# Two attentions with 16-wide heads: scores from float32r parts, two heads in TensorE's rows, maxima over two banks

## What was changed

The parts of q and k are two float32r values instead of three bfloat16 ones: 48 rows hold three products of a head, and a 49th its maximum. Heads of a group come in two pairs; the second head of a pair sits 64 rows below the first, and two matmuls follow each other, one in each set of rows. One maxima step fills two banks (one for each head), and one VectorE instruction reduces both. The keys-first scores go to three single banks in turn, 512 queries at a time, with one exponential for each bank; a group has two halves of 512 queries. The maxima run 40 pairs ahead of the exponentials. Values are read in place, without a staged copy. The rows of ones are memset before any load of heads. The loops are written out in full.

```diff
-Q_RUNS = [(0, 3), (1, 2), (2, 1)]
-K_RUNS = [(0, 3), (0, 2), (0, 1)]
-ROWS = 6 * HD
-MAX_ROW = ROWS
+HALVES = 2
+SPAN = T // HALVES
+STEPS = HALVES * NT * 2
+PAIRS_OF_MAX = 2 * NT * 2
+SLOTS = 3
+RING = 2
+ST_BANKS = 3
+MAX_ROW = 3 * HD
 EXT = MAX_ROW + 1
+AHEAD = 8
+TURN_STEP = STEPS - AHEAD + 2
+PV_STEP = (7, 8, 9, 10, 12, 14, 16, 18)
+OUT_STEP, TURN_OUT_STEP, FINISH_STEP = 19, 20, 21
...
+    high, low = sb("high", [P, 2, T], F32R), sb("low", [P, 2, T], F32R)
...
-                    nc.scalar.copy(part[0:M, n % 2, 0, :], tile_of(n)).then_inc(s_part, 1)
-                    act.wait_ge(s_lo, 2 * n + 1)
-                    nc.scalar.copy(part[0:M, n % 2, 1, :], rest[0:M, n % 2, :]).then_inc(s_part, 1)
+                        act.wait_ge(s_mm, b_mm + n + 1)
+                    wait_stored(act, n)
+                    nc.scalar.copy(high[0:M, n % 2, :], tile_of(n)).then_inc(s_high, 1)
...
-                    dve.wait_ge(s_part, 2 * n + 1)
-                    nc.vector.tensor_tensor(rest[0:M, n % 2, :], tile_of(n), part[0:M, n % 2, 0, :],
-                                            ALU.subtract).then_inc(s_lo, 1)
-                    dve.wait_ge(s_part, 2 * n + 2)
-                    nc.vector.tensor_tensor(part[0:M, n % 2, 2, :], rest[0:M, n % 2, :], part[0:M, n % 2, 1, :],
-                                            ALU.subtract).then_inc(s_lo, 1)
+                    dve.wait_ge(s_high, b_high + n + 1)
+                    wait_stored(dve, n)
+                    nc.vector.tensor_tensor(low[0:M, n % 2, :], tile_of(n), high[0:M, n % 2, :],
+                                            ALU.subtract).then_inc(s_low, 1)
...
+    q = sb("q", [P, SLOTS, 2, T], F32R)
+    k = sb("k", [P, SLOTS, KP, T], F32R)
+    q_bits, k_bits = q[:].bitcast(F32), k[:].bitcast(F32)
+    prob = sb("prob", [P, 4, GROUP, SPAN])
+    osb = sb("osb", [P, SPAN])
+    mx = sb("mx", [P, 2, 2, 2, NT, 2])
+    mcol = sb("mcol", [P, 4 * NT])
+    mrow = sb("mrow", [4 * NT, P], F32R)
...
+    max_at, turn_at = {}, {}
+    ring = []
+    for at in range(-PAIRS_OF_MAX, TOTAL):
+        n = at + PAIRS_OF_MAX
+        if at >= 0:
+            n = at + PAIRS_OF_MAX + AHEAD
+        todo = list(range(PAIRS_OF_MAX + AHEAD)) if at == -1 else [] if at < 0 else [n]
+        for m in todo:
+            if m < GROUPS * PAIRS_OF_MAX:
+                max_at.setdefault(at, []).append(m)
+                ring.append(("pair", m))
+            if at == -1 and m == PAIRS_OF_MAX + 1:
+                turn_at[0] = m
+                ring.append(("turn", 0))
+        if at >= 0 and at % STEPS == TURN_STEP and at // STEPS + 1 < GROUPS:
+            turn_at[at // STEPS + 1] = at
+            ring.append(("turn", at // STEPS + 1))
+    ring_of = {job: r for r, job in enumerate(ring)}
+    def banks(job):
+        first = ST_BANKS + 2 * (ring_of[job] % RING)
+        return ps[:, first:first + 2, :]
+    def st(at, hf):
+        return ps[:, (2 * at + hf) % ST_BANKS, :]
...
+            def load(g):
+                s, slot = loaded[g % SLOTS][0], g % SLOTS
+                for hf in range(2):
+                    heads = slice(g * GROUP + hf, (g + 1) * GROUP, 2)
+                    sp.dma_start(q_bits[64 * hf:64 * hf + 2 * HD, slot, :, :], q_dram[:, heads, :]).then_inc(s, 16)
+                    sp.dma_start(q_bits[64 * hf + 2 * HD:64 * hf + 3 * HD, slot, :, :], q_dram[0:HD, heads, :]).then_inc(s, 16)
+                    if not OWN_KEYS:
+                        heads = slice(g, g + 1)
+                    sp.dma_start(k_bits[64 * hf:64 * hf + HD, slot, :, :], k_dram[0:HD, heads, :]).then_inc(s, 16)
+                    sp.dma_start(k_bits[64 * hf + HD:64 * hf + 3 * HD, slot, :, :], k_dram[:, heads, :]).then_inc(s, 16)
+            def place_max(g):
+                sp.wait_ge(s_mrow, b_mrow + g + 1)
+                for hf in range(2):
+                    row = 64 * hf + MAX_ROW
+                    sp.dma_start(q_bits[row:row + 1, g % SLOTS, :, :], mrow[2 * NT * hf:2 * NT * hf + 2 * NT, :].bitcast(F32)).then_inc(
+                        placed[g % 2][0], 16)
...
+            sp.wait_ge(s_one, b_one + 2)
...
+            for hf in range(2):
+                nc.gpsimd.memset(k_bits[64 * hf + 32:64 * hf + 64, :, :, :], 1.0).then_inc(s_one, 1)
...
+            def max_pair(m):
+                g, p, qt, c = place(m)
+                slot = g % SLOTS
+                if m % PAIRS_OF_MAX == 0:
+                    s, b = loaded[slot]
+                    pe.wait_ge(s, b + LOADS * (g // SLOTS + 1))
+                wait_bank(pe, ("pair", m))
+                for hf in range(2):
+                    rows = slice(64 * hf, 64 * hf + MAX_ROW)
+                    mm = nc.tensor.matmul(banks(("pair", m))[:, hf, :], q[rows, slot, p, qt * P:(qt + 1) * P],
+                                          k[rows, slot, p % KP, 512 * c:512 * c + 512], start=True, stop=True)
+                mm.then_inc(s_mm, 1)
...
+            def scores(at):
+                g, half, j, p = step_of(at)
+                slot = g % SLOTS
+                if at % STEPS == 0:
+                    s, b = placed[g % 2]
+                    pe.wait_ge(s, b + 32 * (g // 2 + 1))
+                for hf in range(2):
+                    rows = slice(64 * hf, 64 * hf + EXT)
+                    mm = nc.tensor.matmul(st(at, hf), k[rows, slot, p % KP, j * P:(j + 1) * P],
+                                          q[rows, slot, p, SPAN * half:SPAN * half + SPAN], start=True, stop=True)
                 mm.then_inc(s_st, 1)
...
+                pe.wait_ge(s_exp, b_exp + 2 * ((HALVES * g + half) * 2 * NT + 2 * j + 2))
                 for hh in range(GROUP):
-                    mm = nc.tensor.matmul(O[32 * hh:32 * hh + 32, c // 2, cut], vst[:, par, j, kh(hh), :],
-                                          prob[:, (j % 2) * GROUP + hh, 256 * c:256 * c + 256],
-                                          start=j == 0 and c % 2 == 0, stop=j == NT - 1 and c % 2 == 1)
-                if c == 3:
-                    mm.then_inc(s_pv, 1)
-            def o_turn(g):
-                pe.wait_ge(s_oev, g + 1)
-                for t in range(NT):
-                    mm = nc.tensor.transpose(O[:, t // 4, (t % 4) * P:(t % 4 + 1) * P], osb[:, t * P:(t + 1) * P],
-                                             chip.ident[:])
+                    mm = nc.tensor.matmul(O[32 * hh:32 * hh + 32, :], vext[:, j, g * GROUP + hh if OWN_KEYS else g, :],
+                                          prob[:, j % 4, hh, :], start=j == 0, stop=j == NT - 1)
+                mm.then_inc(s_pv, 1)
...
+            scores(0)
+            for at in range(TOTAL):
+                pe.wait_ge(s_exp, b_exp + 2 * at + 1)
+                if at + 1 < TOTAL:
+                    scores(at + 1)
+                for m in max_at.get(at, []):
+                    max_pair(m)
+                n = half_ended(at, TURN_OUT_STEP)
+                if n is not None:
+                    o_turn(n)
+                for job in pv_at.get(at, []):
+                    pv(*job)
+                if turn_at.get(at // STEPS + 1) == at and at % STEPS == TURN_STEP:
+                    max_turn(at // STEPS + 1)
...
+                for hf in range(2):
+                    nc.scalar.activation(prob[:, j % 4, 2 * p + hf, :], st(at, hf), ACT.Exp,
+                                         scale=SCALE).then_inc(s_exp, 1)
...
+            def reduce_pair(m):
+                g, p, qt, c = place(m)
+                dve.wait_ge(s_mm, b_mm + m + 1)
+                nc.vector.tensor_reduce(mx[:, g % 2, :, p, qt, c], banks(("pair", m)), AX.X, ALU.max).then_inc(s_red, 1)
...
+                    nc.vector.tensor_reduce(mcol[:], mx[:, g % 2].rearrange("p a b t c -> p (a b t) c"), AX.X, ALU.max,
+                                            negate=True).then_inc(s_neg, 1)
...
+                rows = f[:, half * (NT // 2):(half + 1) * (NT // 2), g * GROUP * HD:(g + 1) * GROUP * HD]
+                nc.vector.tensor_tensor(rows.rearrange("p t (h e) -> p t h e", e=HD), both[:, :, :, 0:HD],
+                                        rden[:].unsqueeze(3).broadcast_to([P, NT // 2, GROUP, HD]),
+                                        ALU.mult).then_inc(s_out, 1)
```

More of the change, by code:

```diff
@@ L975, in split_qk, with by_heads @@
         ab, tmp = sb("ab", [P, 2, 2, T]), sb("tmp", [P, 2, 2, T])
[L976 to L980, removed]
         s_bias, s_rot, s_res, s_pt = (
             chip.sem(f"{name}_{n}") for n in ("biased", "rotated", "result", "pool_rotated"))
-    s_store = [chip.sem(f"{name}_stored{i}") for i in range(2)]
-    def by_heads(parts):
-        return parts.rearrange("s e h t -> s h e t")
+    res = sb("res", [P, 2, T])
+    high, low = sb("high", [P, 2, T], F32R), sb("low", [P, 2, T], F32R)
+    def by_heads(rows):
+        return rows.rearrange("e h t -> h e t")
     units = []
@@ L1001, in split_qk @@
     tiles = [(u, i) for u, unit in enumerate(units) for i in range(len(unit[2]))]
-    per = 2 if rope else 1
```

(197 more changed lines are left out.)

201 lines of the change are left out of this document (42 added, 159 removed).

## What the kernel has to compute

```python
# L1_attn: 8 key/value heads, biases, rotary embedding
q, k = rope(x @ wq + bq), rope(x @ wk + bk)
k, v = repeat(k, 4), repeat(x @ wv + bv, 4)
out = softmax(q @ k.T / sqrt(16)) @ v
# L2_attn: 32 key/value heads, no bias, and an output product
out = (softmax(q @ k.T / sqrt(16)) @ v) @ w_o.T
```

## Baseline

| | us |
|---|---|
| time, median of 3 (lowest, highest) | 2824.91 (2819.14, 2826.78) |
| profiled execution: time, span | 2823.69, 2821.9 |
| TensorE busy in the whole span | 2376.8 (84%) |
| VectorE, ScalarE busy | 1475.5 (52%), 1247.3 (44%) |
| `attend` of L1_attn: stretch up to the first staged values | 1133 to 1198 |
| `attend` of L1_attn: last stretch | 1595 to 1638 |
| `attend` of L2_attn: stretch up to the first staged values | 1800 to 1877 |
| `attend` of L2_attn: last stretch | 2274 to 2320 |

### One profiled run, no edit

One profiled execution on the slowest core, in us unless ns is written; L12 is line 12 of the kernel. 1 busy time (PEld: TensorE's weight loads), 2 busy tenths in 40 slices (PEclk: granted clock), 3 DMA queues, 4 the chain that ended last, 5 costly groups with the idle time before them and its releaser, 6 DMA issues. The chain is left out here.

```text
span 2821.9 us, 36229 instructions
## 1 busy us (share of the span) xinstructions
PE 2376.8 (84%) x12928; PEld 1296.4 (46%) x12928; DVE 1475.5 (52%) x2491; ACT 1247.3 (44%) x1599; POOL 640.1 (23%) x478
## 2 busy tenths in 40 slices
PE   4979999999997776599999957599989996999657
PEld 3657777777776532223333223233333333444434
DVE  3564545554542545678777554287778723112253
ACT  3536565555653322065656632136655662000331
POOL 1645656565651124000000022100000001001021
PEclk8989999999998887699999968799999998999778
DMA  4861111111103111100000002401021003000001
GB/s 112 247 186 42 41 56 52 56 45 56 52 27 106 42 51 53 49 14 16 15 15 15 1 15 75 113 14 24 23 44 25 1 16 120 0 0 0 17 4 53
DMA packets 76898, 133.98 MB, mean 47 GB/s; under 512 B 29848, under 2 KB 39320, under 8 KB 74480
## 3 DMA queue, kind: packets, MB, share of 16 engines
q1 hardware_dynamic: 76784, 132.35, 15.7%
HBM read 94.44 MB, written 37.62 MB: 47 GB/s over the span
## 5 line engine op out<-in xcount | busy, mean ns | idle before, releaser
L2151 POOL TENSOR_TENSOR l0a_p_low<-yT,l0a_p_high 128x1024 fp32r<-128x1024 f32 (+7 forms) x256 | 386.1, 1536 | 281.9 <-ACT l0a_p_high L2179 281.9
L1432 DVE TENSOR_REDUCE l2a_mx<-ps 128x1 f32<-128x512 f32 x512 | 338.1, 689 | 125.6 <-PE ps L1273 124.2
L1432 DVE TENSOR_REDUCE l1a_mx<-ps 128x1 f32<-128x512 f32 x512 | 336.9, 688 | 112.2 <-PE ps L1273 110.3
L2212 DVE TENSOR_REDUCE l0a_mx<-ps 128x1 f32<-128x512 f32 (+3 forms) x384 | 203.5, 554 | 236.1 <-PE ps L2058 145.7
L1399 ACT ACTIVATE l2a_prob<-ps 128x1024 f32<-128x1024 f32 x256 | 250.5, 1019 | 131.3 <-PE ps L1312 93.7
L1399 ACT ACTIVATE l1a_prob<-ps 128x1024 f32<-128x1024 f32 x256 | 250.6, 1019 | 129.9 <-PE ps L1312 93.7
L173 POOL TENSOR_TENSOR applied<-prepared,neghalf 128x2 f32<-128x2 f32 x64 | 58.4, 913 | 900.0 <-DVE prepared L154 900.0
L1273 PE MATMUL ps<-l1a_k,l1a_q 96*128 96x512 bf16 x512 | 199.0, 398 | 64.6 <-DMA l1a_k<-l1a_k_parts 47.7
L2168 ACT ACTIVATE yT<-ps 128x1024 f32<-128x1024 f32 (+7 forms) x256 | 166.4, 650 | 186.9 <-PE ps L2080 122.9
L1273 PE MATMUL ps<-l2a_k,l2a_q 96*128 96x512 bf16 x512 | 192.0, 389 | 47.2 <-DMA l2a_k<-l2a_k_parts 34.4
L2179 ACT CAST l0a_p_high<-yT 128x1024 fp32r<-128x1024 f32 (+7 forms) x256 | 172.6, 674 | 7.1
(11 more groups left out here) (303 smaller groups left out, 4357.3 us busy)
## 6 DMA issues: line engine op xcount, KB each, us to landing
l0a_q<-l0a_q SPq DMA_DIRECT2D x32, 512.0 KB, 3.3
l0q_woh<-in_l0a_wo SPq DMA_DIRECT2D x16, 512.0 KB, 5.6
l0a_q<-f SPq DMA_DIRECT2D x32, 256.0 KB, 4.7
l0a_q<-l0q_q_pe SPq DMA_DIRECT2D x32, 256.0 KB, 3.6
l0a_recip_rows<-l0a_recip_row SPq DMA_DIRECT2D x32, 256.0 KB, 3.4
l0a_o<-l0a_o_pair SPq DMA_DIRECT2D x16, 512.0 KB, 2.8
yT<-l0a_o SPq DMA_DIRECT2D x16, 512.0 KB, 3.3
l0q_wqnT<-in_l0a_wqnT SPq DMA_DIRECT2D x16, 192.0 KB, 3.5
```

The costliest lines, as they stand in the source:

```text
L1432: nc.vector.tensor_reduce(mx[:, m // NT, m % NT, c:c + 1], MB[c], AX.X, ALU.max).then_inc((s_red0, s_red1)[c], 1)
L2151: nc.gpsimd.tensor_tensor(p_low[:, j % 4, P * j:T], prob[:, j % 4, P * j:T], p_high[:, j % 4, P * j:T], ALU.subtract).then_inc(s_pl, 1)
L2212: nc.vector.tensor_reduce(mx[:, qt, c:c + 1], bank(par, n)[:, 0:width], AX.X, ALU.max).then_inc(s_red, 1)
```

## Forecast, written ahead of the run

VectorE (40 us) and ScalarE (38) were to bound a group instead of TensorE. Groups 208 us, less 24 for starts and 20 for last groups, plus 6 for splitting, save 170 us: 2,660 us, range 2,590 to 2,770.

## On the chip

Run time went down by 2.2%.

The changed kernel takes 2761.24 us (median of 4 runs, 2757.59 to 2762.65) against 2825.0 before (median of 4 runs of the same series): ratio 0.9776, 95% interval 0.9758 to 0.9793. The profiled execution took 2762.35 us with a span of 2760.6; TensorE's mean granted clock fell from 0.927 to 0.903.

A forecast was written before the change was run, and what follows sets the result against it.

The forecast's parts named there:

- A group would fall from 56 to 43 us: Steady state of both attention loops: a four-head group takes 43 us, 13 less, saving 208 us over eight groups in each.
- the two score products: TensorE in the loops: 24.1 and 19.1 us fall to about half each, some 22 us less, leaving about 31 us.
- VectorE with 40 us, and ScalarE with 38, would be the limit, with 3 us of waits: Regular group: VectorE's double reductions about 40 us, ScalarE's halved exponentials about 38, plus 3 us of waits: 43 us.
- The last group would gain 3 us, the first as much as others: Ends of each loop: the last group, already without maxima, gains some 10 us less a layer; the first gains 13.
- Half the clock in the loop: Rival in the loops: TensorE at half clock needs 62 us a group, 6 more, kernel about 2,950 us; slower had 0.11.
- The start, 12 us more a layer: Before the first exponential: 40 double reductions and memsets ahead of the loads lose together about 12 us a layer.
- the splitting, 3 us less a layer: Splitting q and k into parts: fewer operations give back a few us, 6 in the sum.
- The sum: Whole kernel: 208 - 24 - 20 + 6 = 170 us saved.

## Looking back

### Why the prediction was right in its direction and wrong in its size

**The main cause of the measured outcome.** The kernel is 63.8 us faster because pairs of score matmuls in separate rows of TensorE overlap, which shortens a regular group of heads from 56.0 to 47.9 us. When every such matmul read all 112 rows instead, so that the two of a pair followed one another, with TensorE at full clock and the rest of the change in place, the group took 58.4 us and the kernel 2905.7, slower than before. The other parts of the change by themselves make a group 2.4 us longer. The Trainium skill names the mechanism on its page "TensorE: Matmul & The Clock Gate", in Part 3, "Packing small matmuls — row/col tiling": matmuls placed in different tiles of the array run at the same time. The traces agree: 0.50 us for a pair of scores in separate rows, with both started within 0.01 us, and 0.74 for two in the same rows, with the second 0.34 us behind.

**A group would fall from 56 to 43 us: wrong, it fell to 47.9.** The forecast took the two score products' 24.1 and 19.1 us to halve, 22 us less. The maxima came near it (24.1 to 12.8 us), the keys-first scores did not (19.1 to 16.5), 13.9 us less in all. A pair of these scores took only 0.60 us before, since the second matmul started 0.22 us after the first, not two full durations of 0.38; a pair in separate rows takes 0.50, which is the length of a single float32r matmul there. Nor can such savings be taken whole from TensorE's busy time: the products overlap one another, and with the products with the values (20.3 to 17.0) they fell by 17.2 us together, but the busy time by 12.7. TensorE's need was put at 31 us and is 39.8.

**VectorE with 40 us, and ScalarE with 38, would be the limit, with 3 us of waits: wrong, and for a regular group this is the step that failed.** VectorE's size was right (40.0 us in the loop), its role not, and 7.9 us lie between it and the period. With half of the columns reduced, VectorE was busy for 23.4 us and a group still took 47.90. The period is set by a loop of TensorE and ScalarE in program order. With three single banks, the next scores wait for the first exponential (0.46 us in which TensorE stands), and a product of 1.06 us in every second step keeps the next scores back (0.58 us in which ScalarE stands). With the product cut in two and spread over consecutive steps, two steps fell from 2.86 to 2.48 us and a group to 45.2. The Trainium skill's page "TensorEngine Tiling (Array Packing)", section "PSUM Bottleneck", says that packing speeds up TensorE but not the reading out of PSUM, which may become the limit after a fourfold speedup. Here, with two matmuls side by side, the reading by VectorE isn't the limit: its reduced work moved nothing in the group.

**The last group would gain 3 us, the first as much as others: wrong.** The last group grew in both layers, 37.1 to 46.8 us, and two things are seen in it. The first is the halved exponentials, which the forecast counted against ScalarE in a regular group but not here, where no maxima run beside them. One block of keys for four heads and 1024 queries, at full clock and without maxima, goes by this row of the kernel before and two of this row of the changed one:

```profile
1613.14 3.85 ACT L1399 ACTIVATE l1a_prob<-ps 128x1024 f32<-128x1024 f32 x4 [0.74 <-PE ps L1312]
...
1541.84 2.27 ACT L1402 ACTIVATE l1a_prob<-ps 128x512 f32<-128x512 f32 x4 [0.34 <-PE ps L1332]
```

That is 4.59 us against 2 x 2.61, or 0.63 us more in each block, some 5 us for a whole group (an estimate). The second is the clock: the last group ran at a mean of 0.82, before at 1.00. Its first half took 25.8 us at 0.80; the half ahead of it, with the same 32 exponentials and only five of the 16 reductions, took 22.4 at 1.00. What the second half would take at full clock no run shows. The first group takes 1.6 and 1.3 us more than before, at 0.69 to 0.71 in its first half; its stretch holds four steps (eight exponentials) more than a group. Against the forecast of -13 us for the first group and -3 for the last, the two fell short by about 54 us in the two layers: 2 x (1.5 + 13 + 9.7 + 3).

**Half the clock in the loop, named as the way to a slower kernel: right as a mechanism, small in size.** It was said to cost 6 us a group everywhere. In the profiled execution three of the halves in the middle took 26.5 to 27.9 us instead of 23.9, 10 us in all. The kernel before had such falls too: one middle group took 59.2 us in L1 and one 61.2 in L2, at clocks of 0.97 and 0.94, 8 us in all. Four-microsecond stretches of one of the changed kernel's long halves show where the clock falls:

```profile
1254.00:1258.00 4.00, 2.87 (x16) 1.31 (x16) 3.90 (x5) 3.62 (x8) 0.00 (x0) 0.92 0.04 5
1258.00:1262.00 4.00, 3.11 (x14) 0.72 (x14) 2.62 (x3) 1.22 (x4) 0.00 (x0) 0.50 0.00 0
1262.00:1266.00 4.00, 4.00 (x16) 1.18 (x16) 1.23 (x1) 1.67 (x4) 0.00 (x0) 0.50 0.00 0
1266.00:1270.00 4.00, 4.00 (x26) 0.95 (x24) 2.45 (x2) 2.00 (x4) 0.00 (x0) 0.80 0.01 4
```

It falls after the steps that hold no product, with TensorE busy for 2.87 of 4 us, and comes back behind the products that follow one another. With the maxima matmuls of those steps made twice, no long half was left in the middle of either layer. The total was 2765.9 us all the same; in the execution that was profiled, the slowest of four (2788.2 us), the last groups ran at clocks of 0.50 to 0.66 instead, and the start of L2 was 14.3 us longer.

**The start, 12 us more a layer, and the splitting, 3 us less a layer: about right in size, in part by luck.** The start costs 7.9 and 14.9 us. The forecast gave the memsets that now precede the loads as one reason, yet the first maxima come earlier than before: 14.6 instead of 18.8 us into the start in L1, 22.6 instead of 24.9 in L2. What grew is the time from there to the first exponential, 47.3 to 59.4 and 51.6 to 68.8 us; with half of the columns reduced, the starts fell by 11.3 and 13.1 us. The splitting gave 9.7 us in L1 and, as far as the stretch with L1_ffn tells, nothing in L2 (+1.5).

**The sum.** Of 170 us forecast, 64 came. The six middle groups of each layer gave 98.5 instead of 156 us, first and last groups fell short by the 54 us, and the rest evens out. What stays open: how long the first half of a layer, and the second half of its last group, would be at full clock. With extra matmuls put between the maxima of the start (2798.3 us in all) the clock rose to 1.00 there but was back at 0.50 before the loop, and no run put more work into the last group.

### What to carry to other kernels

The saving from two matmuls side by side is to be taken from a pair's measured span, not as half of their durations: before, the second already overlapped the first. When the busy times of three engines come out nearly equal (39.8, 40.0 and 36.0 us here), the period need not be the largest of them (it was 47.9); lay out one step in program order and look for the instruction (here a 1.06 us product) that keeps back the work another engine waits for, and spread it. A stage in which the engine that was relieved has little to do (the last group here) can lose by the same change: it paid for the halved exponentials and fell from a clock of 1.00 to 0.82.

### What the runs showed of the hardware

- TensorE stayed at a granted clock of 0.50 through both loops, in a stretch shown busy for 49.2 of 50 us, with float32r matmuls of 48 and 49 rows, one after another, and fp32 products. With 112 rows in the same loop the clock was 1.00, at 53.9 busy of 58.5 us.
- Two float32r matmuls of 512 columns took 0.74 us in the same 112 rows, the second started 0.34 us after the first, and 0.50 in separate rows, both started within 0.01 us; two bfloat16 ones of 97 rows took 0.60 before.
- VectorE's reduction of two banks at once took 1.225 us for 1024 columns, against twice 0.689 for 512: 0.15 us saved a pair.
- ScalarE's exponentials of 1024 columns came in fours of 3.85 us, those of 512 columns in fours of 2.27: 0.69 us more for the same 4096 columns.
